# Masking two later samples whole in the front, keeping them in DRAM, and fetching them into the padded image

**Profile.** How to read it: one execution, slowest core, us unless ns; L and a number is a source line. 1 busy time by engine, 2 the same in 40 slices (tenths; PEclk the granted TensorE clock), 3 DMA queues, 4 the chain that set the end, 5 groups by cost and what they waited for, 6 DMA issues and landing times. The chain is left out here.

```text
span 799.1 us, 11619 instructions; the slowest of 8 cores (791.7 to 799.1 us)
## 1 busy us (share of the span) xinstructions
PE 731.3 (92%) x4268; PEld 501.9 (63%) x4268; DVE 706.7 (88%) x660; ACT 549.8 (69%) x1136; POOL 1.8 (0%) x5
## 2 busy tenths in 40 slices
...
DMA packets 30484, 79.84 MB, mean 100 GB/s; under 512 B 7558, under 2 KB 13262, under 8 KB 30170
## 3 DMA queue, kind: packets, MB, share of 16 engines
...
## 5 line engine op out<-in xcount | busy, mean ns | idle before, releaser
L1957 DVE TENSOR_TENSOR_SCAN hb<-da,hb 128x1570 f32<-128x1570 f32 (+1 forms) x80 | 271.9, 3420 | 1.0 <-ACT da L1589 0.6
L1025 PE MATMUL ps<-pad,conv_w 128*128 128x392 f32 x432 | 152.3, 496 | 0.0
L1091 PE MATMUL ps<-xt,up_k 123*121 123x256 f32 (+2 forms) x512 | 146.8, 419 | 4.1 <-ACT xt L1453 3.4
L1127 PEld LDWEIGHTS ps<-down_k,ys 121*128 121x128 f32 x1152 | 140.8, 192 | 11.7 <-issue 6.9
L1127 PE MATMUL ps<-down_k,ys 121*128 121x121 f32 (+2 forms) x1152 | 144.3, 275 | 0.0
L1978 DVE TENSOR_TENSOR hb<-hb,c_t 128x3136 f32<-128x3136 f32 (+1 forms) x47 | 140.5, 2997 | 0.1
L1463 ACT ACTIVATE ys<-ps 121x512 f32<-121x512 f32 x144 | 84.2, 593 | 65.0 <-PE ps L1091 59.7
L1025 PEld LDWEIGHTS ps<-pad,conv_w 128*128 128x128 f32 x432 | 80.5, 190 | 60.3 <-issue 7.9
L1589 ACT ACTIVATE da<-dx_t,a_neg 128x784 f32<-128x784 f32 x128 | 114.0, 940 | 5.5 <-DVE hb L1957 3.9
L1927 DVE TENSOR_TENSOR hb<-dx_t,b_t 128x3136 f32<-128x3136 f32 x32 | 109.2, 3416 | 2.5 <-PE ps L1232 1.5
L1091 PEld LDWEIGHTS ps<-xt,up_k 123*121 123x121 f32 x512 | 80.4, 185 | 35.5 <-ACT ys L1463 8.7
...
## 6 DMA issues: line engine op xcount, KB each, us to landing
...
b_t<-scr SPq DMA_DIRECT2D x36, 392.0 KB, 4.5
c_t<-scr SPq DMA_DIRECT2D x36, 392.0 KB, 4.3
...
xa<-in_x SPq DMA_DIRECT2D x6, 392.0 KB, 4.5
...
out<-xb SPq DMA_DIRECT2D x6, 392.0 KB, 2.5
...
```

Source lines behind the costliest of these rows:

```text
L1025: mm = nc.tensor.matmul(out, conv_w[:, c, tap, m * P:(m + 1) * P], pad[:, c, r0:r0 + HH // 2, tap % 3:tap % 3 + WW], start=False, stop=(i ...
L1091: mm = nc.tensor.matmul(out[0:KP, at:at + len(tiles) * P], up_k[1 - p][0:KP + 2, 4 * a + b, :], x16[0:KP + 2, pa[0]:pa[-1] + 1:2, pb[0]:pb ...
L1127: mm = nc.tensor.matmul(img(ps[:, reg, 0:17 * WW])[:, h + h0:h + h1, w + w0:w + w1], ys[0:KP, y % NY, at + n * P:at + (n + 1) * P], down_k ...
L1957: nc.vector.tensor_tensor_scan(h, a, b, 0.0, ALU.mult, ALU.add).then_inc(scan_done, 1)
```

**Timings so far.**

| what | us |
|---|---|
| median of 3 runs | 801.48 (800.56 to 802.6) |
| the profiled execution's own time | 801.03 |
| its span on the slowest core | 799.1 |
| VectorE busy | 706.7 (88%) |
| TensorE matmul busy | 731.3 (92%) |
| ScalarE busy | 549.8 (69%) |
| DMA packets, megabytes | 30484, 79.84 |

**Task.**

```python
def _get_mask(x, mask_weight, filt):
    mu_x, mu_y = _get_mu(x)          # weighted row and column centres of each channel
    m = jnp.abs(posX - mu_x) + jnp.abs(posY - mu_y)
    m = 1.0 - m * mask_weight.reshape(1, depth, 1, 1)
    m = jnp.maximum(m, -1.0)
    return jnp.where(filt.reshape(1, depth, 1, 1) == 1.0, m, 1.0)

mask = _get_mask(x, mask_weight, filter)
x_relu = jnp.maximum(x * mask, 0.0)
out = lax.conv_general_dilated(x_relu, weight, (1, 1), padding=[(1, 1), (1, 1)], ...)

x = x + _L0_conv_ref(_gn(x), ...)    # masked convolution
x = x + _L1_conv_ref(_gn(x), ...)    # FIRST pass of the sampling layer
x = x + _L2_conv_ref(_gn(x), ...)    # selective scan, 3 levels, 4 branches
x = x + _L3_conv_ref(_gn(x), ...)    # LAST pass of the sampling layer
```

**Change tried.**

`mm` and the second normalization are gone. The front now builds the mask of samples 2 and 3 on VectorE (`md`, into `y1`), masks the image where it stands in `b_t` or `c_t` (`mx`), and ScalarE applies relu there. A transfer keeps each chunk in DRAM (`keep`), and another one (`fetch`) puts it into the 28x28 inside of `pad`, in rows of 28 numbers, after the convolution of the sample before. The lists of SyncE, TensorE, ScalarE and VectorE are laid anew throughout.

```diff
-MSK_SEQ = [(MASK, 0), (MASK, 1), (ROWS, 0), (MASK, 2), (ROWS, 1), (ROWS, 2), (MASK, 3), (ROWS, 3)]
+MSK_SEQ = [(MASK, 0), (MASK, 1), (ROWS, 0), (ROWS, 1), (ROWS, 2), (ROWS, 3)]
...
+        masked_of = nc.dram_tensor("masked_of", [len(AHEAD), NC, P, HW], F32, kind="Internal").ap()
...
+                def keep(s, c):
+                    i = AHEAD.index(s)
+                    sp.wait_ge(ahead_relu, NC * i + c + 1)
+                    sp.dma_start(masked_of[i, c], ahead_image(s, c)[:, :]).then_inc(ahead_spilled[i][c], 16)
+
+                def fetch(s, c):
+                    i = AHEAD.index(s)
+                    sp.wait_ge(ahead_spilled[i][c], 16)
+                    sp.wait_ge(conv_sum, 4 * s)
+                    sp.dma_start(inner(c), img(masked_of[i, c])).then_inc(pad_in[c], 16)
...
                 def bl(s, u):
-                        sp.wait_ge(*centred(AHEAD[0], u, 2))
+                        sp.wait_ge(ahead_spilled[0][u], 16)
                 def cl(s, u):
-                        sp.wait_ge(*centred(AHEAD[1], u, 2))
+                        sp.wait_ge(ahead_spilled[1][u], 16)
...
                     if g == 0 and n in (0, 3):
-                        pe.wait_ge(relu_done, 2 * s + n // 3 + 1)
+                        if s in AHEAD:
+                            pe.wait_ge(x_loaded[n // 3][s], 16)
+                            pe.wait_ge(pad_in[n // 3], 16 * (AHEAD.index(s) + 1))
+                        else:
+                            pe.wait_ge(relu_done, 2 * s + n // 3 + 1)
...
                 def gn(s, k, c):
-                    if k == CONV_GN and s in AHEAD:
-                        act.wait_ge(x_loaded[c][s], 16)
-                        spare_free(s, k, c)
-                        nc.scalar.activation(inner(c), image(s, k, c), ACT.Identity, bias=bias, scale=scale).then_inc(ahead_normed[c], 1)
...
-                def mm(s, c):
-                    ...
-                    for h in range(HH):
-                        ins = nc.scalar.activation(msk[:, h * WW:(h + 1) * WW], dist[:, 1, c, :], ACT.Identity, bias=dist[:, 0, c, h:h + 1])
...
                 def relu(s, c):
                     act.wait_ge(*masked(s, c))
+                    if s in AHEAD:
+                        nc.scalar.activation(ahead_image(s, c)[:, :], ahead_image(s, c)[:, :], ACT.Relu).then_inc(ahead_relu, 1)
+                        return
...
                 def md(s, c):
+                    rows = y1 if s in AHEAD else msk
+                    if s in AHEAD and NC * AHEAD.index(s) + c:
+                        dve.wait_ge(ahead_masked, NC * AHEAD.index(s) + c)
+                    nc.vector.tensor_tensor(img(rows[:, :]), dist[:, 0, c, :]..., dist[:, 1, c, :]..., ALU.add)...
                 def mx(s, c):
+                    if s in AHEAD:
+                        dve.wait_ge(ahead_rows, NC * AHEAD.index(s) + c + 1)
+                        image = ahead_image(s, c)[:, :]
+                        nc.vector.scalar_tensor_tensor(out=image, in0=y1[:, :], scalar=-1.0, in1=image, op0=ALU.max, op1=ALU.mult).then_inc(ahead_masked, 1)
+                        return
```

The lists where VectorE turns to the first scan (`sc.0.0@0`), and where the fetches stand in the list of SyncE:

```diff
 DVE
-fin.1.1.2@0 mr.0.1@2 mx.0@1 mr.0.1@1 mr.1.1@1 mr.1.1@2 ms.1@1 ms.1@2 mc.1@2 mc.1@1 mb.1@2 mb.1@1 md.1@1 mr.0.0@3 sp4.0@0
-mx.1@1 mr.1.0@3 sp4.1@0 ms.0@3 mc.0@3 dl@0 mb.0@3 mr.0.1@3 mr.1.1@3 db.0@0 sc.0.0@0
+fin.1.1.2@0 mr.0.0@3 mr.1.0@3 ms.0@3 ms.1@1 mx.0@2 mc.0@3 md.1@2 mc.1@1 mx.1@2 mb.0@3 mr.0.1@3 md.0@3 mx.0@3 mr.1.1@3
+ms.1@3 mc.1@3 mb.1@1 md.1@1 mx.1@1 sp4.0@0 sp4.1@0 mb.1@3 dl@0 md.1@3 mx.1@3 db.0@0 sc.0.0@0
 SP
+sx.3.1@0 sx.3.0@0 fetch.0@2 sx.3.2@0 fetch.1@2 sx.3.3@0 cl.7@0 bl.9@0 cl.6@0
+sx.3.2@1 fetch.1@3 sx.3.3@1 cl.6@1 cl.8@1 bl.8@1 cl.7@1 fetch.0@3 bcw.0@2
```

More of the change, by code:

```diff
@@ new lines @@
+sx.2.1@1 bcw.2@1 sx.2.0@1 bl.2@1 bl.3@1 bl.4@1 cl.2@1 cl.3@1 bl.5@1 cl.5@1 cl.4@1 bl.6@1 bl.7@1 sx.3.1@1 sx.3.0@1
+sx.3.2@1 fetch.1@3 sx.3.3@1 cl.6@1 cl.8@1 bl.8@1 cl.7@1 fetch.0@3 bcw.0@2 bl.0@2 bl.9@1 cl.9@1 bcw.1@2 spill@2
+load.0@3 load.1@3 cl.0@2 bl.1@2 sx.0.2@2 cl.1@2 sx.1.3@2 store.0@0 bcw.2@2 cl.2@2 bl.2@2 sx.2.2@2 bl.3@2 sx.2.1@2
+sx.2.0@2 store.1@0 sx.2.3@2 cl.3@2 bl.5@2 bl.4@2 cl.5@2 cl.4@2 back@1 sx.3.0@2 sx.3.1@2 sx.3.3@2 sx.3.2@2 bl.6@2
+bl.7@2 cl.6@2 bl.8@2 cl.7@2 bl.9@2 cl.9@2 cl.8@2 bcw.0@3 sx.0.2@3 bl.0@3 bcw.1@3 cl.0@3 sx.1.3@3 cl.1@3 bl.1@3 bcw.2@3
@@ new lines @@
+turn.1.0.3@0 wc.3.3@0 up.1.0.2@0 up.1.0.3@0 gm1.2.1@0 down.1.0.0@0 gm1.4.0@2 up.1.0.4@0 up.1.0.5@0 down.1.0.1@0
+gm2.2.1@0 warm.1.0@0 up.1.0.6@0 down.1.0.2@0 turn.1.1.0@0 down.1.0.3@0 turn.1.1.1@0 up.1.0.7@0 gm1.4.1@2 down.1.0.4@0
+warm.1.1@0 gm1.0.0@1 up.1.0.8@0 gm2.4.0@2 down.1.0.5@0 gm1.5.1@3 turn.1.1.2@0 down.1.0.6@0 gm1.5.0@3 turn.1.1.3@0
+warm.1.2@0 up.1.1.0@0 down.1.0.7@0 gm2.5.1@3 gm2.4.1@2 up.1.1.1@0 gm2.5.0@3 down.1.0.8@0 gm2.0.1@1 warm.1.3@0
+gm2.0.0@1 up.1.1.2@0 up.1.1.3@0 up.1.1.4@0 down.1.1.0@0 down.1.1.1@0 up.1.1.5@0 gm1.3.0@0 down.1.1.2@0 warm.1.4@0
@@ new lines @@
+up.1.1.6@0 down.1.1.3@0 down.1.1.4@0 up.1.1.7@0 warm.1.5@0 up.1.1.8@0 gm2.3.0@0 down.1.1.5@0 down.1.1.6@0 down.1.1.7@0
+warm.1.6@0 down.1.1.8@0 warm.1.7@0 warm.1.8@0 gm1.3.1@0 warm.1.9@0 warm.1.10@0 gm2.3.1@0 f1@0 f2@0 f3@0 warm.1.11@0
+conv.0.0@1 v.0@0 bc.0@0 yi.0@0 v.1@0 conv.0.1@1 conv.0.2@1 bc.1@0 conv.1.0@1 v.2@0 conv.0.3@1 red.0@0 bc.2@0 red.1@0
+conv.1.1@1 conv.1.2@1 conv.0.4@1 conv.0.5@1 conv.1.3@1 conv.1.4@1 conv.1.5@1 z@0 conv.2.0@1 yi.1@0 red.2@0 conv.2.1@1
+conv.2.2@1 gm1.2.0@1 red.3@0 cen.0@0 conv.3.0@1 conv.3.1@1 var.0@0 conv.3.2@1 conv.2.3@1 gm2.2.0@1 conv.3.3@1
@@ new lines @@
+turn.1.0.0@1 turn.1.0.1@1 yi.2@0 conv.2.4@1 turn.1.0.2@1 red.4@0 up.1.0.0@1 conv.3.4@1 turn.1.0.3@1 cen.1@0 conv.2.5@1
+up.1.0.1@1 red.5@0 conv.3.5@1 up.1.0.2@1 var.1@0 gm1.2.1@1 up.1.0.3@1 v.3@0 seed.1.0@1 gm2.2.1@1 down.1.0.0@1
+up.1.0.4@1 up.1.0.5@1 up.1.0.6@1 down.1.0.1@1 up.1.0.7@1 down.1.0.2@1 turn.1.1.0@1 down.1.0.3@1 up.1.0.8@1 up.1.1.0@1
+down.1.0.4@1 down.1.0.5@1 down.1.0.6@1 turn.1.1.1@1 down.1.0.7@1 turn.1.1.2@1 up.1.1.1@1 turn.1.1.3@1 up.1.1.2@1
+down.1.0.8@1 red.6@0 up.1.1.3@1 up.1.1.4@1 up.1.1.5@1 red.7@0 up.1.1.6@1 yi.3@0 seed.1.1@1 up.1.1.7@1 down.1.1.0@1
@@ new lines @@
+down.1.1.1@1 gm1.3.0@1 down.1.1.2@1 gm2.3.0@1 down.1.1.3@1 up.1.1.8@1 down.1.1.4@1 down.1.1.5@1 down.1.1.6@1
+down.1.1.7@1 down.1.1.8@1 cen.2@0 conv.0.0@2 red.8@0 gm1.3.1@1 conv.0.1@2 gm2.3.1@1 var.2@0 conv.1.0@2 conv.1.1@2 f1@1
+red.9@0 f2@1 conv.0.2@2 f3@1 bc.0@1 v.0@1 conv.0.3@2 v.1@1 conv.0.4@2 bc.1@1 conv.1.2@2 conv.0.5@2 red.10@0 conv.1.3@2
+conv.1.4@2 v.2@1 red.11@0 conv.1.5@2 conv.2.0@2 cen.3@0 yi.0@1 red.0@1 red.1@1 var.3@0 conv.2.1@2 bc.2@1 conv.2.2@2
+conv.3.0@2 cen.0@1 conv.3.1@2 gm1.2.0@2 var.0@1 yi.1@1 bo.0@0 conv.2.3@2 bo.1@0 red.2@1 z@1 conv.3.2@2 gm2.2.0@2
@@ new lines @@
+conv.2.4@2 conv.2.5@2 turn.1.0.0@2 conv.3.3@2 red.3@1 turn.1.0.1@2 up.1.0.0@2 conv.3.4@2 conv.3.5@2 cen.1@1
+turn.1.0.2@2 yi.2@1 gm1.2.1@2 turn.1.0.3@2 up.1.0.1@2 var.1@1 red.4@1 up.1.0.2@2 up.1.0.3@2 up.1.0.4@2 gm2.2.1@2
+seed.1.0@2 down.1.0.0@2 gm1.1.1@0 up.1.0.5@2 down.1.0.1@2 up.1.0.6@2 up.1.0.7@2 turn.1.1.0@2 down.1.0.2@2 v.3@1
+red.5@1 up.1.0.8@2 down.1.0.3@2 down.1.0.4@2 down.1.0.5@2 turn.1.1.1@2 up.1.1.0@2 turn.1.1.2@2 down.1.0.6@2
+down.1.0.7@2 turn.1.1.3@2 down.1.0.8@2 up.1.1.1@2 up.1.1.2@2 up.1.1.3@2 up.1.1.4@2 seed.1.1@2 up.1.1.5@2 gm1.3.0@2
@@ new lines @@
+down.1.1.0@2 up.1.1.6@2 down.1.1.1@2 down.1.1.2@2 down.1.1.3@2 up.1.1.7@2 up.1.1.8@2 down.1.1.4@2 down.1.1.5@2
+down.1.1.6@2 down.1.1.7@2 gm2.3.0@2 gm1.1.0@0 down.1.1.8@2 red.6@1 red.7@1 seed.0.0@0 gm1.3.1@2 cen.2@1 yi.3@1
+gm2.3.1@2 var.2@1 z@2 f1@2 gm2.1.0@0 red.8@1 f2@2 turn.0.0.0@0 turn.0.0.1@0 f3@2 turn.0.0.2@0 turn.0.0.3@0 up.0.0.0@0
+bc.0@2 gm2.1.1@0 up.0.0.1@0 up.0.0.2@0 up.0.0.3@0 down.0.0.0@0 bc.1@2 up.0.0.4@0 up.0.0.5@0 up.0.0.6@0 bc.2@2
+up.0.0.7@0 down.0.0.1@0 red.9@1 turn.0.1.0@0 down.0.0.2@0 down.0.0.3@0 v.0@2 down.0.0.4@0 v.1@2 turn.0.1.1@0
@@ new lines @@
+up.0.0.8@0 up.0.1.0@0 down.0.0.5@0 down.0.0.6@0 turn.0.1.2@0 up.0.1.1@0 down.0.0.7@0 turn.0.1.3@0 down.0.0.8@0
+up.0.1.2@0 up.0.1.3@0 up.0.1.4@0 up.0.1.5@0 red.10@1 up.0.1.6@0 seed.0.1@0 red.11@1 down.0.1.0@0 down.0.1.1@0 cen.3@1
+up.0.1.7@0 down.0.1.2@0 up.0.1.8@0 v.2@2 yi.0@2 red.0@2 red.1@2 down.0.1.3@0 down.0.1.4@0 down.0.1.5@0 down.0.1.6@0
+down.0.1.7@0 down.0.1.8@0 var.3@1 conv.0.0@3 cen.0@2 conv.0.1@3 conv.0.2@3 conv.1.0@3 conv.1.1@3 conv.1.2@3 yi.1@2
+var.0@2 red.2@2 conv.0.3@3 conv.1.3@3 conv.0.4@3 conv.0.5@3 conv.1.4@3 red.3@2 conv.1.5@3 cen.1@2 conv.2.0@3 gm1.2.0@3
@@ new lines @@
+yi.2@2 conv.3.0@3 gm2.2.0@3 conv.2.1@3 turn.1.0.0@3 conv.3.1@3 turn.1.0.1@3 up.1.0.0@3 up.1.0.1@3 conv.2.2@3 var.1@2
+red.4@2 conv.2.3@3 red.5@2 v.3@2 conv.2.4@3 conv.3.2@3 turn.1.0.2@3 conv.3.3@3 conv.2.5@3 conv.3.4@3 turn.1.0.3@3
+up.1.0.2@3 up.1.0.3@3 conv.3.5@3 up.1.0.4@3 bo.0@1 gm1.2.1@3 seed.1.0@3 down.1.0.0@3 up.1.0.5@3 up.1.0.6@3 up.1.0.7@3
+red.6@2 down.1.0.1@3 red.7@2 gm2.2.1@3 bo.1@1 turn.1.1.0@3 down.1.0.2@3 up.1.0.8@3 cen.2@2 down.1.0.3@3 up.1.1.0@3
```

(88 more changed lines are left out.)

237 lines of the change are left out of this document (50 added, 187 removed).

**Effect.** Slower: a run takes 1.9% more time than it did.

The kernel after the change takes 816.03 us (median of 4 runs, 815.3 to 817.75) against 801.49 us: a ratio of 1.0187, 95% interval 1.0174 to 1.0199. It is 14.5 us slower, where 2.5 us of gain were forecast. In a few executions of the kernels some cores of a die showed a lower granted clock and the time was 15 us or more longer; they are left out of the medians, means and ratios.

What follows compares the result with a forecast made beforehand. The prediction took VectorE to set the pace from 120 to about 745 us, with ScalarE slack. Its sum was 801.5 - 4.9 + 2.5, near 799; it predicted 799.0 us, range 793.5 to 805.5.

Steps and rivals of the forecast that it cites:

- VectorE loses 4.9 us of work in the full stretch: From 120 to about 745 us: four multiplies of samples 2 and 3 leave VectorE, with small centring work; 4.9 us less.
- The first scan starts 2.5 us late: In the front: four mask builds and four multiplies add 7.8 us to VectorE; partly absorbed by gaps, first scan delayed 2.5 us.
- the rival: At samples 2 and 3, fetches delay queued loads; VectorE waits 3 to 4 us each, ending near 806; slower side 0.28.
- ScalarE's mask work is worth nothing: From 120 to about 745 us: 112 small mask activations, some 25 us of ScalarE, lie off the path.
- The tail behind the scans keeps its length: After 745 us: the tail, on TensorE, keeps its length.

**Why the prediction was wrong.**

The change costs 14.5 us, and 10.7 of them come from the new order of the instruction lists behind the first scan: with the old lists put back there, and the new masking kept, the kernel took 805.3 us against 816.0. The work that left VectorE gave nothing back in either order.

- VectorE loses 4.9 us of work in the full stretch, and the time falls by it: this step failed. The work did leave: in the same 625 us of core 2 VectorE's busy time fell from 617.0 to 607.6 us (9.4 us, which also counts work moved elsewhere). But the stretch from the first scan to the last grew from 624.1 to 630.7 us (mean of eight cores). The new order alone is not the reason: with the old lists behind the first scan the stretch was 626.2 us, and 624.7 with the transfers of the masked images cut to one row as well, still no shorter than before. VectorE's idle time between 125 and 725 us took the place of the work: 7.8 us before, 14.0 with the old lists put back, 17.7 after. I read "VectorE is 98% busy" as "VectorE alone sets the pace"; TensorE was busy 79.04 of the same 80 us. In the old order the new idle time is spread over many waits (on core 2 for operands from ScalarE, from transfers and for TensorE, none above 1.7 us), and which of them holds the pace stays open. In the new order the largest one is that of the scan's product until TensorE has summed the buffer that it overwrites, 5.5 us of 17.4 on core 2.
- The relaid lists got no term in the sum at all. Of 1890 pieces in both versions of the lists some 700 change their place among the others, and I priced that at zero. That is the missing 10.7 us: with the old lists behind the first scan the ratio to before is 1.0050 (1.0033 to 1.0066) instead of 1.0187. New lists up to 440 us and old ones behind gave 812.2 us, so more of it seems to arise early, though those runs scattered from 807.6 to 817.1. Between 125 and 725 us TensorE's granted clock is 0.97 before, 0.95 after and 0.97 with the old lists put back (mean of eight cores), so the clock goes with the order too.
- The forecast takes the time of a typical core. It is that of the slowest of eight. The mean core lost 7.7 us (796.5 to 804.2), the slowest of eight 15 (799.3 to 814.3). The new order has a hole of 1.2 us in TensorE at about 421 us, on all eight cores. On the slowest core the granted clock fell behind it to 0.50, that is 1.2 GHz, and VectorE waited 4.17 us; a neighbour with the same hole kept 1.00 and did not wait. In two further kernels with the new lists the slowest core had the same wait, 4.05 and 4.25 us. With the old lists behind the first scan no core has it, and the slowest core is 3.7 us above the mean instead of 10.1.
- The first scan starts 2.5 us late, because eight pieces of VectorE arrive in the front: the size was near, 3.5 us measured (112.5 to 116.0), but the cause was another one. With the masks, multiplies and relus of samples 2 and 3 cut to one image row, 6 us of VectorE gone, the scan started at 117.1 us, and the kernel took 814.5. What remains is the order of the front or the waits and transfers added there: the last add of sample 0's first pass comes 2.5 us later, and ScalarE turns to the first operand 1.6 us later than that accounts for. Which piece does it stays open.
- The transfers that fetch the masked images into the padded one have no term in the sum; in the rival they hold up the loads behind them, and the kernel ends near 806. One of them landed after 7.6 us. They are nearly free in the old order: cutting them to a row moved 805.3 to 804.1, within the intervals. In the new order cutting them gave 5.8 us, 810.2 against 816.0, so the rival had a part: the spread behind the second fetch was issued in 4.16 us instead of 1.04. This does not add to the 10.7 us, since some 4.6 of the 5.8 arise only together with the new order.
- ScalarE's mask work is worth nothing: no run speaks against it: ScalarE fell from 549.8 to 523.7 us busy, and no form of the kernel got faster than before. The 28 small activations of a chunk took 5.95 us together before, 0.21 us each and not 0.24.
- The tail behind the scans keeps its length: held, 55.4 us before, 54.9 after.

The ledger from 816.0 down to the 800.8 us of the kernel before in the same series: 10.7 for the order behind the first scan; of the 4.5 left, about 1 for the fetches and 3.1 to 3.9 for the late first scan (how late it was in the two kernels with the old lists behind it); and nothing for the 4.9 us of VectorE's work. What the mechanism would give with a front as short as the old one was not run, so whether it is worth anything in itself stays open.
